# Host-made stencil table, half-image loads, four image buffers, and a new order on the SP and ACT queues of an image-to-experts kernel

## The diff under test

- The stencil matrices come from the host in a table (`stencil_table`, 768 floats per partition); VectorE's building of them, the bands in `small` and the taps in `params` go.
- Images 0 and 1 are loaded, scaled, summed and rounded by halves, upper halves first. `first_edges` replaces `edges_inside(0)`: it takes the same 18 products in another order, with its waits at each six.
- There are four image buffers. On SP the loads stand in another order, seam rows ahead of loads, and SP issues the transfers that ACT issued (`small` late part, `D`, `dft`, the router's and the experts' biases). ACT issues the parameters, the stencil table and the early part of `small`.
- On VectorE `c_decay` stands ahead of the seam tables and of the lower halves' `gray_lo`; `gray_rest(5)`, `(6)` and `(7)` stand earlier. On ACT so do `gray_first(4)` to `(7)`.
- In the last layer norm ACT takes the deviation of batch 2 ahead of its normalising of batch 1.

The core of the diff (what only follows from it, such as the counts that `grays` and `part_of` give, is left out):

```diff
-        NX = 3
+        NX = 4
-        stencil_parts = prod[:].rearrange("p a b c w -> p (a b c w)")[:, 0:18 * P].rearrange(
-            "p (y f x l) -> p y f x l", y=3, f=2, x=3)
+        stencil_in = prod[:].rearrange("p a b c w -> p (a b c w)")[:, 0:6 * P]
+        PARTS = [(0, 0), (1, 0), (0, 1), (1, 1)] + [(b, None) for b in range(2, B)]
...
-            sp.dma_start(small[:, 0:EARLY], A["small_table"][:, 0:EARLY]).then_inc(s_const, 16)
-            for b in range(NX):
-                load_image(b)
+            for lh in range(LH):
+                for b in range(2):
+                    sp.dma_start(image[:, b, :, lh], x[b, :, lh * P:(lh + 1) * P, :].rearrange("c p m -> p c m")
+                                 ).then_inc(s_image[b] if lh else s_half[b], 16)
+            load_image(2)
             load_image(3)
+            sp.dma_start(small[:, EARLY:], A["small_table"][:, EARLY:]).then_inc(s_late, 16)
+            sp.dma_start(d_row[:], A["D"].rearrange("(a m) -> a m", a=1)).then_inc(s_late, 16)
+            sp.dma_start(dft[:].rearrange("p a b -> p (a b)"), A["dft_table"]).then_inc(s_late, 16)
+            seam_rows(0)
             load_image(4)
-            seam_rows(0)
+            load_image(5)
             sp.wait_ge(s_kq, MP // KCH)
...
-            load_image(5)
             seam_rows(1)
             load_image(6)
             load_image(7)
...
             act.dma_start(params[:], A["params"]).then_inc(s_param, 16)
-            act.dma_start(small[:, EARLY:], A["small_table"][:, EARLY:]).then_inc(s_late, 16)
-            act.dma_start(d_row[:], A["D"].rearrange("(a m) -> a m", a=1)).then_inc(s_late, 16)
-            act.dma_start(dft[:].rearrange("p a b -> p (a b)"), A["dft_table"]).then_inc(s_late, 16)
+            act.dma_start(stencil_in, A["stencil_table"]).then_inc(s_stencil_in, 16)
+            act.dma_start(small[:, 0:EARLY], A["small_table"][:, 0:EARLY]).then_inc(s_const, 16)
...
-            powers(far_at, range(8), Q)
-            gray_first(0)
-            powers(far_at, range(8, NB), Q).then_inc(s_far, 1)
-            gray_first(1)
-            act.wait_ge(s_st0, 5)
-            act.activation(stencil[:, 0], stencil_parts[:, 0], ACT.Copy).then_inc(s_sth, 1)
-            gray_hi(0)
-            gray_hi(1)
+            gray_first(0, 0)
+            act.wait_ge(s_stencil_in, 16)
+            act.activation(stencil[:, 0].rearrange("p f x l -> p (f x l)"), stencil_in, ACT.Copy).then_inc(s_sth, 1)
+            gray_first(1, 0)
+            powers(far_at, range(4), Q)
+            gray_hi(0, 0)
+            gray_hi(1, 0)
+            gray_first(0, 1)
+            gray_first(1, 1)
+            powers(far_at, range(4, NB), Q).then_inc(s_far, 1)
+            gray_hi(0, 1)
+            gray_hi(1, 1)
             powers(decay_at, range(Q), 1).then_inc(s_decay, 1)
...
+            def first_edges():
+
+                for st, x in ((0, 0), (1, 0), (0, 1)):
+                    if st:
+                        pe.wait_ge(s_stencil, 1)
+                    elif x:
+                        pe.wait_ge(s_glo, 2)
+                    else:
+                        pe.wait_ge(s_sth, 1)
+                        pe.wait_ge(s_ghi, 2)
+                    for f in range(2):
+                        for dx in range(3):
+                            pe.matmul(EDGE[f], stencil[:, st, f, dx, :], gray[:, x, 0, 0:2, dx:dx + M],
+                                      start=(st + x + dx == 0), stop=False)
...
-            for dy in range(3):
-                dve.tensor_tensor(stencil_parts[:, dy], BAND[dy].unsqueeze(1).unsqueeze(1).broadcast_to([P, 2, 3, P]),
-                                  taps[:, :, dy, :].unsqueeze(3).broadcast_to([P, 2, 3, P]), ALU.mult).then_inc(s_st0, 1)
-            for dy in (1, 2):
-                dve.wait_ge(s_st0, 2 + dy)
-                dve.tensor_tensor(stencil_parts[:, 0], stencil_parts[:, 0], stencil_parts[:, dy], ALU.add).then_inc(s_st0, 1)
...
-            gray_rest(5)
+            gray_rest(6)
+            gray_rest(7)
             gray_lo(4)
             gray_lo(5)
             dve.wait_ge(s_kfc, 4)
             products(0)
-            gray_rest(6)
-            gray_rest(7)
             gray_lo(6)
             gray_lo(7)
             products(1)
...
-            for n, (b0, b1) in enumerate(BATCHES):
-                deviation(n)
-                if n < ACT_BATCHES:
-                    act.wait_ge(s_shift, n + 1)
...
+            deviation(0)
+            normalise(0)
+            deviation(1)
+            deviation(2)
+            normalise(1)
+            deviation(3)
```

More of the change, by code:

```diff
@@ L71, in shape_constants @@
     row, col = pos, freq
-    bands = [(row - col == dy - 1) for dy in range(3)]
     ramp = np.broadcast_to(col, (P, P))
@@ L78, in shape_constants @@
     upto = np.broadcast_to((np.arange(E)[None, :] <= np.arange(E)[:, None]).reshape(1, -1), (P, E * E))
-    small = np.concatenate([np.stack(bands + [row == col, ramp], 1).reshape(P, -1), seam.reshape(P, -1),
+    small = np.concatenate([np.stack([row == col, ramp], 1).reshape(P, -1), seam.reshape(P, -1),
                             1 - is_lo, is_lo, row < col, np.ones((P, P)), upto, pos,
@@ L96, in front @@
     small, eps_t, bank, wr1, br1 = keep["small"], keep["eps"], keep["bank"], keep["wr1"], keep["br1"]
[L97 to L100, removed]
+    IDENT = small[:, 0:P]
+    SEAM = [small[0:18, (2 + i) * P:(3 + i) * P] for i in range(2)]
     IS_HI, IS_LO = small[0:18, EARLY - 2:EARLY - 1], small[0:18, EARLY - 1:EARLY]
@@ L155, in front @@
         s_image = [sem(f"s_image{i}") for i in range(NX)]
+        s_half = [sem(f"s_half{i}") for i in range(2)]
+        s_stencil_in = sem("s_stencil_in")
         s_const, s_param, s_late = sem("s_const"), sem("s_param"), sem("s_late")
@@ L589, in _ @@
                               ).then_inc(s_stencil, 1)
-            gray_lo(0)
-            gray_lo(1)
+            gray_lo(0, 0)
+            gray_lo(1, 0)
+            gray_rest(0, 1)
+            gray_rest(1, 1)
+            dve.wait_ge(s_ct, 1)
+            dve.wait_ge(s_cz, 1)
+            dve.wait_ge(s_far, 1)
+            for mh in range(2):
+                r = slice(64 * mh, 64 * mh + 64)
+                dve.tensor_tensor(c_decay[r, :, mh, :], bank[2][r, 0:P].unsqueeze(2).broadcast_to([64, MP, NB]),
+                                  far[r], ALU.mult).then_inc(s_cd, 1)
@@ L593, in _ @@
+            gray_lo(0, 1)
+            gray_lo(1, 1)
+            dve.wait_ge(s_const, 16)
             dve.wait_ge(s_seam, 1)
@@ L604, in _ @@
                                       ALU.mult).then_inc(s_seam_st, 1)
-            dve.wait_ge(s_ct, 1)
-            dve.wait_ge(s_cz, 1)
-            dve.wait_ge(s_far, 1)
-            for mh in range(2):
-                r = slice(64 * mh, 64 * mh + 64)
-                dve.tensor_tensor(c_decay[r, :, mh, :], bank[2][r, 0:P].unsqueeze(2).broadcast_to([64, MP, NB]),
-                                  far[r], ALU.mult).then_inc(s_cd, 1)
             gray_rest(2)
@@ L1462, in pack_params, with lay_out_stencil @@
     return np.concatenate([parts[n] for n, _ in PARAMS], 1)
+def lay_out_stencil(taps):
+    table = np.zeros((P, 2, 3, P), np.float32)
+    for dy in range(3):
+        to = np.arange(max(0, 1 - dy), min(P, P + 1 - dy))
+        table[to + dy - 1, :, :, to] = taps[:, dy, :]
+    return table.reshape(P, -1)
 def kernel(**inputs):
@@ L1475 @@
     tables["params"] = pack_params(given)
+    tables["stencil_table"] = lay_out_stencil(given["scharr"][:, 0])
     for n in ("W1", "b1", "W2", "b2"):
```

112 lines of the change are left out of this document (62 added, 50 removed).

## What the kernel has to compute

```python
gray = einsum('bchw,c->bhw', x, (0.2989, 0.587, 0.114))
edges = conv2d(gray, scharr, padding='SAME')          # 2 filters, 3 x 3
h = abs(edges).sum(axis=1) / 2                        # (8, 256, 256)
K = einsum('mn,mln->ml', C_re, exp(exp(log_dt) * -exp(A_log) * t))   # filter, length 256
h = layernorm(h + irfft(rfft(h, 512) * rfft(K, 512))[:256] + h * D)  # along the rows
gates = softmax(relu(h @ Wr1 + br1) @ Wr2 + br2); top 2 of 8
out = layernorm(h + shared_expert(h) + sum of the 2 chosen experts, weighted)
```

## Baseline

| | |
|---|---|
| median of 3 runs | 487.93 us (487.59 to 488.6) |
| the profiled execution | 488.83 us, of which the span of its instructions is 487.0 us |
| busy in the span | PE 441.9 us, DVE 359.2, ACT 313.7, POOL 234.9 |
| first instruction of the second block | 128.57 us |

### Its profile

How to read it: one execution, slowest core, us unless ns; L and a number is a source line. 1 busy time by engine, 2 the same in 40 slices (tenths; PEclk the granted TensorE clock), 3 DMA queues, 4 the chain that set the end, 5 groups by cost and what they waited for, 6 DMA issues and landing times.

```text
span 487.0 us, 9032 instructions
## 1 busy us (share of the span) xinstructions
PE 441.9 (91%) x3414; PEld 401.4 (82%) x3414; DVE 359.2 (74%) x485; ACT 313.7 (64%) x574; POOL 234.9 (48%) x162
## 2 busy tenths in 40 slices
PE   0798979988699999999999999999999999999991
PEld 0575645535399999999999999999999999999991
DVE  5914796471399959689869788987888888767885
ACT  5574213244595457688867967787786878665582
POOL 3012677880000135388676858786785866331000
PEclk9999989999689999999999999999999999999997
DMA  8404621011000098568776758776775777106404
GB/s 285 139 20 140 248 100 39 4 44 66 21 0 3 12 354 300 201 225 283 230 282 210 257 188 304 253 259 226 240 279 194 259 272 265 40 34 212 146 17 157
DMA packets 28033, 82.89 MB, mean 170 GB/s; under 512 B 3461, under 2 KB 18382, under 8 KB 21206
## 3 DMA queue, kind: packets, MB, share of 16 engines
q1 hardware_dynamic: 23008, 70.08, 42.1%
q0 software_dynamic: 3744, 10.23, 5.7%
q10 hardware_dynamic: 1238, 2.01, 1.2%
HBM read 72.59 MB, written 9.31 MB: 168 GB/s over the span
## 4 chain that ended last, share of the span: by engine, by line
PE 60%; DVE 8%; ACT 2%; issue 2%; DMA 1%; POOL 1%; SPq 0%; DVEq 0%; ACTq 0%; POOLq 0%
PE psum L1059 28%; PE psum L1044 23%; PE psum L1037 4%; PE psum L1039 3%; PE psum L1073 2%; DMA odd<-in_W_dram 1%; DVE h_lo L1158 1%; DVE w_lo L1129 1%; POOL h_hi L867 1%; DVE hrow L1357 1%; DVE stats L1341 1%; DVE w_lo L1209 1%; DVE w_lo L1134 0%; ACT hrow L1007 0%; ACT w_hi L903 0%
## 5 line engine op out<-in xcount | busy, mean ns | idle before, releaser
L1044 PE MATMUL psum<-x_split,w_hi 128*128 128x256 f32 x736 | 120.8, 287 | 7.0 <-DVE w_lo L1209 3.0
L1059 PE MATMUL psum<-w_hi,h_hi 128*128 128x256 f32 x440 | 126.6, 288 | 0.2 <-DVE h_lo L1158 0.2
L1059 PE MATMUL psum<-w_lo,h_hi 128*128 128x256 f32 x440 | 124.5, 283 | 0.0
L1059 PE MATMUL psum<-w_hi,h_lo 128*128 128x256 f32 x440 | 124.5, 283 | 0.0
L1044 PEld LDWEIGHTS psum<-x_split,w_hi 128*128 128x128 f32 x736 | 102.9, 195 | 8.8 <-DVE w_lo L1129 4.7
L1158 DVE TENSOR_TENSOR h_lo<-scratch,h_hi 128x1024 fp32r<-128x1024 f32 (+1 forms) x64 | 68.4, 1071 | 26.0 <-POOL h_hi L867 19.9
L873 POOL DMA_INDIRECT xs<-rows_d,sources x39 | 60.3, 1547 | 56.0 <-DVE sources L1306 38.8
L1059 PEld LDWEIGHTS psum<-w_hi,h_hi 128*128 128x128 f32 x440 | 84.4, 192 | 0.4 <-issue 0.4
L1059 PEld LDWEIGHTS psum<-w_lo,h_hi 128*128 128x128 f32 x440 | 84.5, 192 | 0.0
L1059 PEld LDWEIGHTS psum<-w_hi,h_lo 128*128 128x128 f32 x440 | 84.4, 192 | 0.0
L880 POOL DMA_INDIRECT ys_d<-y,places x39 | 71.0, 1821 | 16.0 <-issue 8.2
(11 more groups left out here) (198 smaller groups left out, 744.2 us busy)
## 6 DMA issues: line engine op xcount, KB each, us to landing
raw<-in_W_dram SPq DMA_DIRECT2D x26, 1024.0 KB, 5.1
odd<-in_W_dram SPq DMA_DIRECT2D x26, 1024.0 KB, 5.2
image<-in_x_dram SPq DMA_DIRECT2D x8, 768.0 KB, 5.8
rows_d<-hrow SPq DMA_DIRECT2D x4, 512.0 KB, 2.9
raw<-ys_d SPq DMA_DIRECT2D x8, 256.0 KB, 4.5
odd<-ys_d SPq DMA_DIRECT2D x8, 256.0 KB, 6.3
b_rows<-in_b_dram ACTq DMA_DIRECT2D x1, 1152.0 KB
out_dram<-hrow SPq DMA_DIRECT2D x1, 1024.0 KB, 4.4
```

The source lines that it names most:

```text
L1044: mm = pe.matmul(to, w[:, wpar, c, i], x_split[:, par, part, c, :], start=(n == 0 and c == 0), stop=(n == 2 and c == 1))
L1059: mm = pe.matmul(RB[:, 0:M] if last and j else G2[par][:, j * M:(j + 1) * M], h[:, par, ic, j * P:(j + 1) * P], w[:, wpar, ic, :], start=( ...
```

## Measured

Change in run time: -2.3%.

The changed kernel took 477.63 us (median of 4 runs, 476.34 to 477.99), the kernel before, run beside it, 488.26 (487.59 to 488.8): a ratio of 0.9772, 95% interval [0.9753, 0.979]. Forecast were 477.2 us, 475.0 to 480.5. The profiled execution was the fastest of the four, 476.34 us with a span of 474.5; that is 1.8 us under the 478.1 of the prediction's sum, which was made against the profiled time before.

The account below looks back on a forecast made before the run. Bounds: the filter's late start, a mid-front stall ahead of `edges(5)`, and VectorE's wait at the end. Front 8.5 + end 2.2 = 10.7 us off 488.83 gives 478.1 profiled, 477.2 median; range 475.0 to 480.5.

Parts of the forecast that it names:

- One bound at the start: ScalarE's earlier work lasts until 8.8, so taking the half before 10.0 could gain at most 1.2 us.
- the size of one step in the middle: After the stall goes, `edges(5)` follows `spectra(1)`: 55.8 + 3.6 = 59.4 us.
- the limit named for the old start: The old filter start at 22.12 needs `c_decay`, which VectorE makes from 16.66 until 21.3.
- Start: Filter start: halves land at 10.0, far powers end at 13.3, filter at 18.0 instead of 22.12; gain 4.1 us.
- SP's order: Seam rows of pair 1 ahead of loads 6 and 7: `edges(3)` at 44.8, 0.7 given back; cumulative gain 4.2 us.
- the slower rival: Everything behind `abs_edges(2)` waits one for one for image 7; landing 20 us after issue gives about 491; 3%.
- Stall: TensorE's 3.36 us idling ahead of `edges(5)` goes; `convolved(0)` at 64.75 instead of 73.66, gain 8.9 us.
- GpSimd: `gray_lo(6)` and `(7)` hold up two GpSimd sums, making filter sum 5 in `spectra(2)` 0.4 us late.
- End: Last layer norm: VectorE's 2.33 us wait for the deviation of batch 2 shrinks to about 0.1; gain 2.2 us.
- The clock did not fall ahead of the filter: Rival: TensorE's clock falls after a new 2.4 us gap ahead of the filter, costing 1.3 us: 478.6; 20%.
- `products(0)` was not late: Rival: `products(0)` at 50.1 makes GpSimd 2 us later, and `spectra(2)` with it: 479.3; 11%.
- the halves did not land as late as whole images: Rival: image 1's second half lands only at 11.1, moving all by 1.1 us: 478.3; 12%.

Follow-up runs that it names:

- the new end alone: The kernel before with only the new order of the last layer norm (deviation of batch 2 ahead of normalising batch 1): 486.18 us.
- `abs_edges(2)` first: Changed kernel with `abs_edges(2)` ahead of `gray_first(6)` and `(7)` on ScalarE: 476.9 us.
- the late loads: Changed kernel with the loads of images 6 and 7 issued behind the five small transfers on SP: 481.92 us.
- the thin `gray_lo`: Changed kernel with the low halves of images 6 and 7 computed for 2 of 256 columns, the rest left out: 476.87 us.
- the old end: Changed kernel with normalising of batch 1 put back ahead of the deviation of batch 2 on ScalarE: 480.33 us.

## Looking back

### Why the prediction was right, and where not

The time and the order of events were right. One bound at the start and the size of one step in the middle were not, the limit named for the old start was only nearly right, and the clock late in `front` had no term.

*Start.* Gain 4.4 us for 4.1. The last half of image 1, issued at 2.30, landed 7.4 us later, at 9.7 (forecast 10.0). ScalarE came to it at 9.75, so the landing and ScalarE's own list met, and the far powers began at 10.06 instead of 10.4. In five of the other profiles the half landed at 9.7 to 10.1, and held ScalarE for up to 0.15 us (its last two half `gray_first` start 0.35 to 0.46 us apart there, 0.30 in the changed kernel). The step that was off is the bound by which ScalarE could have come to this half at 8.8: it left out ScalarE's waits for the stencil table (0.72 us) and for the first half of image 1 (1.00). So an earlier landing of the last half alone had almost nothing of the 1.2 us to give. What stands behind the half counts: with five powers taken from there the filter moved by 0.84 to 1.25 us.

The landings also show how the two queues were served. From SP's queue the first two halves, issued at 0.74 and 1.25, landed at 4.6 and 7.6; from ScalarE's the stencil table and the early part of `small`, issued at 1.20 and 1.68, landed at 5.8 and 7.5. So SP's queue was not served ahead of ScalarE's. This agrees with the taking of turns for which the prediction cited the Trainium skill, DMA: Bandwidth & Descriptors, section Queues, rings and completion order.

The prediction gave `c_decay` as the limit before; it was ready at 21.3, and the filter started at 22.12 because 18 stencil products took 6.76 us. With the same front, the kernel with the new end alone had them in 5.81 us, and its filter started at 20.92, when `c_decay` was ready. So in the profile of the kernel before 0.9 us of the gain is that these products are hidden now; against the other profile of the same front the filter gains 3.2 us.

*SP's order.* Right: 37.61 (forecast 37.7), waits for images at 41.04 and 43.47 (41.4, 43.6), `edges(3)` at 44.64 (44.8), `products(0)` at 47.89 (47.9). The 0.7 us given back is shown by `abs_edges(2)` first, and the one-for-one wait, which was the slower rival's mechanism, by the late loads. From the filter to `edges(3)` it took 26.90 us, as before (26.87): the new order gained 0.6 us at the seam rows and gave as much back at image 7. Images 6 and 7 landed far from the point at which it would have used up the gain.

*Stall.* Right that it goes, 9.7 us at `convolved(0)` for 8.9. Mis-sized was the step from `spectra(1)` to `edges(5)`: 3.6 us by its duration, and 3.14 by the starts (58.52 less 55.38), since in the trace the two groups overlap (55.38 and 3.70 us of busy time are 59.08). Of cause and cure the prediction named both the issues and the place; the runs show that either alone is enough.

*GpSimd.* Right: 0.54 us late for 0.4, and shown to come from `gray_lo` beside the sums. Each side slows the other (sums 1.72 for 1.29, `gray_lo` 2.91 for a pair that takes 1.29 alone, at 45.95 in the kernel with `abs_edges(2)` first), and the thin `gray_lo` ended with the sums. The Trainium skill, SBUF — State Buffer, section Who interferes with whom, says that a VectorE instruction with two inputs in SBUF contends with a GpSimd instruction that reads SBUF, for a shared pair of ports that is locked for one of them. These traces agree.

*End.* Forecast 2.2, measured 1.6 to 2.6. VectorE's wait went wholly.

*The 1.8 us of the profiled run.* At pair 2's transposes the front was 9.06 us shorter, 0.56 more than the 8.5 forecast. From there to the second block took 18.55 us instead of 19.42, 0.87 less by the clock, of which the prediction had no term: the last transposes took 1.09 us in the changed kernel, at a granted clock of 1.00 from 110 to 112, and 1.97 before, at 0.51 from 119.5 to 121. The second block took 2.57 less, 0.37 more than forecast. In the other three runs the time was 1.0 to 1.65 us longer, and the median, 477.63, is 0.43 over the forecast 477.2: small errors, not a forecast to the last half microsecond. That the median came so near is luck in part, since the clock alone moves a single run by more than 0.43 us.

*Rivals.* The clock did not fall ahead of the filter (the gap was 1.68 us, not 2.4), `products(0)` was not late, and the halves did not land as late as whole images. Image 7 made ScalarE wait, at the price that stood in the sum.

### What to carry to other kernels

Where engines work off lists in a fixed order, look at what is queued behind each waiting instruction: loads moved 3.07 us later on a queue cost 2.99 us on the path, and a stall that needed two causes went with either of them removed. Place edits by a point ahead of the noise, not by the median alone: a gain of 0.5 us by the medians at one time was 2.5 at another, and the transposes had 1.7 and 2.4. Before you shorten a gap on TensorE, or open one, read the granted clock of the work behind it.

### What the runs showed that was not expected

Between the transposes of pair 2 and the second block all kernels run the same work, and it took 18.55 to 21.79 us. The changed kernel and the one with the old end come to it within 0.01 us of each other, go on alike up to 102.1, and then part. TensorE's timelines of the changed kernel and of the old end:

```profile
100.09 1.09 PE L515 MATMUL psum<-small,hrow 128*128 128x128 f32 x8 [1.29 <-ACT hrow L346]
101.11 1.06 PE L534 MATMUL psum<-wr,scratch 64*128 64x8 f32 x8
102.10 3.70 PE L504 MATMUL psum<-image,dft 128*128 128x512 f32 x8
...
111.00 1.09 PE L515 MATMUL psum<-small,hrow 128*128 128x128 f32 x8 [1.46 <-ACT hrow L346]
```

```profile
100.08 1.09 PE L515 MATMUL psum<-small,hrow 128*128 128x128 f32 x8 [1.28 <-ACT hrow L346]
101.11 1.06 PE L534 MATMUL psum<-wr,scratch 64*128 64x8 f32 x8
102.09 5.40 PE L504 MATMUL psum<-image,dft 128*128 128x512 f32 x8
...
112.68 1.97 PE L515 MATMUL psum<-small,hrow 128*128 128x128 f32 x8 [1.45 <-ACT hrow L346]
```

The granted clock from 102 to 104 was 1.00 in the first and 0.59 in the second. The same instructions at the same time ran at either level, so the kernel alone does not decide the clock there. What decides it was not tried.
